# Neighbour sum on x itself, degrees through a small DMA, joined sums in a two-layer graph kernel

**Profile.** The page is one execution under the profiler, slowest core; times in us unless marked ns, Lnnn a source line. Parts: engine busy times, 40 slices in busy tenths (PEclk is TensorE's granted clock), DMA queues, the critical chain, the costliest instruction groups (busy, mean ns, idle before and its releaser), DMA issues.

```text
span 453.4 us, 10334 instructions
## 1 busy us (share of the span) xinstructions
PE 432.0 (95%) x3112; PEld 398.9 (88%) x3112; DVE 403.7 (89%) x1355; ACT 295.5 (65%) x715; POOL 209.6 (46%) x302
## 2 busy tenths in 40 slices
PE   2898999999999999999999999999999999999993
PEld 2777999999999999999999999999999999999992
DVE  2599899999999999999999999999999999999775
ACT  2565667666676766667676666767666777766572
POOL 1146444455554445555534555554455555445541
PEclk9999999999999999999999999999999999999998
DMA  7511112121212211131221212122111222210002
GB/s 166 101 48 47 48 48 62 52 66 59 69 46 69 69 44 61 57 69 46 69 69 43 65 55 69 46 69 69 49 60 54 69 51 65 71 48 23 25 26 69
DMA packets 38148, 27.13 MB, mean 60 GB/s; under 512 B 4208, under 2 KB 37616, under 8 KB 38128
## 3 DMA queue, kind: packets, MB, share of 16 engines
q1 hardware_dynamic: 38128, 26.89, 21.3%
HBM read 18.49 MB, written 8.39 MB: 59 GB/s over the span
## 4 chain that ended last, share of the span: by engine, by line
PE 79%; DVE 11%; issue 4%; ACT 2%; DMA 2%; POOL 1%; SPq 0%; DVEq 0%; POOLq 0%
PE bank L774 42%; PE bank L859 17%; PE bank L784 5%; PE bank L838 5%; PE bank L811 2%; PE bank L752 2%; PE bank L867 2%; DMA w_raw<-in_L_gnn_W_dram 2%; DVE picked L529 2%; PE bank L763 1%; PE bank L764 1%; ACT h L415 1%; DVE yb_low L582 1%; DVE stats L563 1%; DVE h_low L577 1%
## 5 line engine op out<-in xcount | busy, mean ns | idle before, releaser
L345 POOL TENSOR_TENSOR rstd<-veps,minus_half 128x2 f32<-128x2 f32 x64 | 44.9, 701 | 130.7 <-DVE veps L572 130.7
L415 ACT ACTIVATE h<-bank,b_col 128x256 f32<-128x256 f32 x128 | 53.5, 469 | 30.0 <-PE bank L774 30.0
L859 PE MATMUL bank<-w2c_high,h_high 128*128 128x258 f32 x256 | 68.4, 294 | 0.3 <-ACT h_high L419 0.3
L277 POOL TENSOR_TENSOR h_sq<-h_sq 128x256 f32<-128x256 f32 x62 | 44.5, 740 | 47.4 <-ACT h_sq L423 47.4
L859 PE MATMUL bank<-w2c_low,h_high 128*128 128x258 f32 x256 | 65.8, 283 | 0.0
L577 DVE TENSOR_TENSOR h_low<-h,h_high 128x512 fp32r<-128x512 f32 x64 | 44.3, 691 | 14.0 <-ACT h_high L419 12.2
L452 ACT ACTIVATE yb_high<-bank 128x256 fp32r<-128x256 f32 x64 | 24.5, 383 | 44.8 <-PE bank L774 44.8
L774 PE MATMUL bank<-u_t_high,w1t_high 128*128 128x256 f32 x256 | 50.7, 280 | 0.0
L774 PE MATMUL bank<-u_t_high,w1t_low 128*128 128x256 f32 x256 | 50.6, 279 | 0.0
L774 PE MATMUL bank<-u_t_low,w1t_high 128*128 128x256 f32 x256 | 50.5, 279 | 0.0
L859 PEld LDWEIGHTS bank<-w2c_high,h_high 128*128 128x128 f32 x256 | 48.7, 190 | 0.5 <-DVE q_sb L588 0.5
(11 more groups left out here) (102 smaller groups left out, 1191.7 us busy)
## 6 DMA issues: line engine op xcount, KB each, us to landing
x_sb<-in_x_dram SPq DMA_DIRECT2D x32, 256.0 KB, 4.5
out_dram<-out_sb SPq DMA_DIRECT2D x32, 256.0 KB, 2.2
adj_sb<-in_adj_dram SPq DMA_DIRECT2D x32, 128.0 KB, 2.1
hub_sb<-in_adj_dram SPq DMA_DIRECT2D x64, 64.0 KB, 4.1
w_raw<-in_L_gnn_W_dram SPq DMA_DIRECT2D x3, 512.0 KB, 4.4
b_rows<-in_L_gnn_b_dram SPq DMA_DIRECT2D x1, 128.0 KB, 4.2
b_col<-in_L_gnn_b_dram SPq DMA_DIRECT2D x1, 2.0 KB, 5.0
gamma_col<-in_L_gnn_gamma_dram SPq DMA_DIRECT2D x1, 2.0 KB, 5.7
```

The source lines that it names most:

```text
L277: ops.tensor_tensor(h_sq2[:, b], h_sq[:, 2 * b], h_sq[:, 2 * b + 1], ALU.add).then_inc(s_h_sq2, 1)
L345: nc.gpsimd.tensor_tensor(rstd, veps[:, :], minus_half[:, :], ALU.pow).then_inc(s_rstd, 1)
L415: nc.scalar.activation(h[:, m], z_banks(i, c)[b][:, (m % 2) * 2 * P:(m % 2 + 1) * 2 * P], ACT.Relu, bias=b1_col[:, m:m + 1]).then_inc(s_h, 1)
L859: mm(ps_q[g][:, 0:D + 2], h_split[part][:, m, g, :], w2c[other][:, m, :], start=((part, m, other) == (HIGH, 0, HIGH)), stop=((part, m) == ...
```

**Timings so far.**

| | before |
|---|---|
| time, median of 3 runs | 453.72 us (453.57 to 453.94) |
| the profiled execution's own time | 455.29 us |
| its span | 453.4 us |
| TensorE (PE) busy | 432.0 us, 95% |
| TensorE weight loads (PEld) busy | 398.9 us, 88% |
| VectorE (DVE) busy | 403.7 us, 89% |
| ScalarE (ACT) busy | 295.5 us, 65% |
| GpSimd (POOL) busy | 209.6 us, 46% |
| share of the chain that ended last | PE 79%, DVE 11%, issue 4%, ACT 2%, DMA 2%, POOL 1% |
| longest waits of VectorE on another engine | 12.2 us for ScalarE's high part of h, 31 times |
| mean granted TensorE clock | 0.997 |

**Task.**

```python
# per graph; x [128,256], adj [128,128], W [256,512]
deg = sum(adj, axis=-1)
agg = (adj @ x) / max(deg, 1e-6)
x   = layernorm(x + relu(concat([x, agg]) @ W.T))

H  = (adj != 0)
Dn = 1 / (H @ adj[0])            # 0 where the sum is not positive
Be = 1 / H.sum(axis=0)
conv(v, W, b) = Dn * (H @ (Be * (H.T @ (v @ W.T)))) + b
h  = layernorm(relu(conv(x, W1, b1))) * gamma + beta
x  = layernorm(x + conv(h, W2, b2) + x)
```

**Patch.**

- First layer: a new `mix_x` multiplies x by the turned adjacency, with out already turned (features on partitions); its high and low parts (`mix_t`) are a second left side of y, so x and mixed x each meet half of W in 256 columns, both graphs in one bank. `yb`, its split, and the split adjacency go.
- Degrees: edges are turned unscaled; Dn goes to DRAM and comes back spread over all partitions (`store_dn`, `spread_dn`), and `scale_g` on VectorE multiplies it in as G leaves PSUM.
- The masked row for Dn is formed on GpSimd (`pick`), and one row sum takes both degree sums.
- The ones-product of the squares (`h_sq`) now stands ahead of `move_u`; ScalarE squares each half of h right behind it.
- Sums over two graphs (`pre1`, `pre2`, `x1_b2`) are joined into one instruction each; the second norm's merge and shift come in the step of their sums.

```diff
+            def store_dn(i, c):
+                slot = c % 2
+                sp.wait_ge(s_dn, nth(i, c))
+                with nc.allow_non_contiguous_dma(reason="128 numbers of each graph"):
+                    sp.dma_start(dn_rows[slot].rearrange("g p -> p g"), dn[:, :]).then_inc(s_dn_row[slot], 16)
+            def spread_dn(i, c):
+                slot = c % 2
+                sp.wait_ge(s_dn_row[slot], loads(i, c))
+                row = dn_rows[slot:slot + 1].to_broadcast([P, 2, P])
+                sp.dma_start(dn_wide[:, slot], row).then_inc(s_dn_wide[slot], 16)
...
# GpSimd
+            def pick(i, c):
+                slot = c % 2
+                pool.wait_ge(s_adj_in[slot], 3 * loads(i, c))
+                pool.wait_ge(s_edges, nth(i, c))
+                nc.gpsimd.tensor_tensor(adj_sb[:, slot, 2:4], edges[:, slot], hub_sb[:, slot], ALU.mult)\
+                    .then_inc(s_picked, 1)
...
# ScalarE
-                nc.scalar.activation(adj_t_split[HIGH][:, c % 2], ps_adj_t, ACT.Copy).then_inc(s_adj_hi, 1)
-                nc.scalar.activation(edges_dn_t[:, :], ps_edn_t, ACT.Copy).then_inc(s_edn_t, 1)
...
+            def copy_mix_t(i, c):
+                act.wait_ge(s_mix_ps, nth(i, c))
+                if later(i, c, 1):
+                    act.wait_ge(s_y_ps, nth(i, c - 1))
+                nc.scalar.activation(mix_t[HIGH][:, :], ps_mix_t[:, :], ACT.Copy).then_inc(s_mix_hi, 1)
...
                     relu_h(i, c - 1, 0)
-                    relu_h(i, c - 1, 1)
                     square_h(0)
+                    relu_h(i, c - 1, 1)
                     square_h(1)
...
# VectorE
             def sum_adj(i, c):
-                nc.vector.tensor_reduce(sums[:, 0:2], a, AX.X, ALU.add).then_inc(s_sums, 1)
-                for g in range(2):
-                    nc.vector.scalar_tensor_tensor(
-                        out=picked[:, g], in0=adj_sb[:, slot, g], scalar=0.0, in1=hub_sb[:, slot, g],
-                        op0=ALU.not_equal, op1=ALU.mult, accum_out=sums[:, 2 + g:3 + g]).then_inc(s_sums, 1)
+                dve.wait_ge(s_picked, nth(i, c))
+                nc.vector.tensor_reduce(sums[:, :], adj_sb[:, c % 2], AX.X, ALU.add).then_inc(s_sums, 1)
...
-                nc.vector.tensor_tensor(edges_dn[:, :], edges[:, :], dn[:, :].unsqueeze(2).to_broadcast([P, 2, P]),
-                                        ALU.mult).then_inc(s_prep, 1)
+            def scale_g(i, c):
+                dve.wait_ge(s_g_ps, nth(i, c))
+                dve.wait_ge(s_dn_wide[c % 2], loads(i, c))
+                if later(i, c, 4):
+                    dve.wait_ge(s_f_ps, nth(i, c - 4, 2, 1))
+                nc.vector.tensor_tensor(g_sb[:, c % 4], ps_g.rearrange("p (g e) -> p g e", g=2), dn_wide[:, c % 2],
+                                        ALU.mult).then_inc(s_g, 1)
...
             def step(i, c):
-                if live(i, c):
-                    low_yb(i, c, 0)
+                if live(i, c + 1):
+                    sum_adj(i, c + 1)
+                    invert_sums(i, c + 1)
                 if live(i, c - 2):
                     scale_q(i, c - 2)
-                if live(i, c):
-                    low_yb(i, c, 1)
...
                 if live(i, c - 2) and not is_last(i, c - 1):
                     gather(i, c - 2, pre2[:, c % 2], stats2, s_pre2, s_stats2)
                 if live(i, c + 2):
+                    mark_edges(i, c + 2)
+                if live(i, c - 2) and not is_last(i, c - 1):
+                    merge(i, c - 2, stats2, mv2, veps2, s_mv2, s_veps2)
+                if live(i, c - 1) and not is_last(i, c - 1):
+                    spread_h(i, c - 1)
+                if live(i, c + 1):
+                    low_part(mix_t, ps_mix_t[:, :], s_mix_hi, s_mix_t, nth(i, c + 1))
+                if live(i, c - 2) and not is_last(i, c - 1):
+                    shift_mean(i, c - 2)
...
+                if live(i, c):
+                    low_part(u_t, ps_u_t[:, :], s_u_hi, s_u_t, nth(i, c))
...
# TensorE
+            def mix_x(i, c):
+                pe.wait_ge(s_adj_t, nth(i, c))
+                pe.wait_ge(s_x_t, nth(i, c))
+                for g in range(2):
+                    for k in range(KD):
+                        last = mm(ps_mix_t[:, (g * KD + k) * P:(g * KD + k + 1) * P],
+                                  x_sb[:, c % 2, g, k * P:(k + 1) * P], adj_t[:, g, :], start=True, stop=True)
+                last.then_inc(s_mix_ps, 1)
...
                     nc.tensor.transpose(ps_adj_t[:, g * P:(g + 1) * P], adj_n[:, g], ident[:, :])
-                    nc.tensor.transpose(ps_edn_t[:, g * P:(g + 1) * P], edges_dn[:, g], ident[:, :])
...
                     for g in range(2):
-                        last = product(ps_y[g][:, :], KD, lambda a, k: x_t[a][:, g, k, :], lambda b, k: wab[b][:, k, :])
-                        last.then_inc(s_y_ps, 1)
+                        product(ps_y[:, g], KD, lambda a, k: x_t[a][:, g, k, :], lambda b, k: wab[b][:, k, 0:D],
+                                first=(g == 0), final=False)
+                    pe.wait_ge(s_mix_t, nth(i, c))
+                    for g in range(2):
+                        last = product(ps_y[:, g], KD, lambda a, k: mix_t[a][:, g, k, :],
+                                       lambda b, k: wab[b][:, k, D:2 * D],
+                                       first=False, final=(g == 1))
+                    last.then_inc(s_y_ps, 1)
...
-                        product(ps_y[g][:, 0:D], 1, lambda a, k: adj_t_split[a][:, c % 2, g, :],
-                                lambda b, k: yb[b][:, g, :], added=True).then_inc(s_p_ps, 1)
...
-                if live(i, c) and not is_last(i, c):
-                    move_u(i, c)
+                if live(i, c + 1):
+                    mix_x(i, c + 1)
                 if live(i, c - 1):
                     pe.wait_ge(s_h_sq1, nth(i, c - 1))
                     for g in range(2):
                         last = mm(ps_q[g][:, STAT:STAT + 1], h_sq1[:, g, :], ones_col[:, 0:1], start=True, stop=True)
                     last.then_inc(s_q_ps, 1)
+                if live(i, c) and not is_last(i, c):
+                    move_u(i, c)
```

More of the change, by code:

```diff
@@ L86, in gnn_hypergraph_kernel @@
         dn = sb("dn", [P, 2])
-        picked = sb("picked", [P, 2, P])
-        edges = sb("edges", [P, 2, P], bf16)
+        dn_wide = sb("dn_wide", [P, 2, 2, P])
+        edges = sb("edges", [P, 2, 2, P], bf16)
         adj_n = sb("adj_n", [P, 2, P])
-        edges_dn = sb("edges_dn", [P, 2, P])
         adj_t = sb("adj_t", [P, 2, P])
-        adj_t_split = [sb(f"adj_t_{part}", [P, 2, 2, P], fp32r) for part in ("high", "low")]
-        edges_dn_t = sb("edges_dn_t", [P, 2, P])
+        edges_t = sb("edges_t", [P, 2, P])
         counts = sb("counts", [P, 2])
@@ L99, in gnn_hypergraph_kernel @@
         x_t = [sb(f"x_t_{part}", [P, 2, KD, P], fp32r) for part in ("high", "low")]
-        yb = [sb(f"yb_{part}", [P, 2, D], fp32r) for part in ("high", "low")]
+        mix_t = [sb(f"mix_t_{part}", [P, 2, KD, P], fp32r) for part in ("high", "low")]
         pre1 = sb("pre1", [P, 2, D])
@@ L166, in gnn_hypergraph_kernel @@
         s_dn = sem("dn_ready")
-        s_prep = sem("prep_ready")
+        s_edges = sem("edges_ready")
+        s_picked = sem("picked_ready")
+        s_dn_row = [sem(f"dn_row_written{i}") for i in range(2)]
+        s_dn_wide = [sem(f"dn_wide_in{i}") for i in range(2)]
         s_adj_ps = sem("adj_transposed")
@@ L311, in _ @@
             sp.dma_start(w2_raw[:, :, :], w2.rearrange("(b p) f -> p b f", p=P)).then_inc(s_w_in[2], 16)
+            store_dn(0, 0)
             load_adj(0, 2)
+            spread_dn(0, 0)
             def step(i, c):
+                if live(i, c - 3):
+                    sp.wait_ge(s_out, nth(i, c - 3, 2, 1))
+                    sp.dma_start(out_d[UNROLL * i + (c - 3)], out_sb[:, (c - 3) % 2]).then_inc(s_stored[(c - 3) % 2], 16)
+                if live(i, c + 1):
+                    store_dn(i, c + 1)
                 if live(i, c + 3):
@@ L345, in inverse_root, with add_b2 @@
                 nc.gpsimd.tensor_tensor(rstd, veps[:, :], minus_half[:, :], ALU.pow).then_inc(s_rstd, 1)
-            def low_part(low, full, high, s_low):
-                nc.gpsimd.tensor_tensor(low, full, high.bitcast(fp32), ALU.subtract).then_inc(s_low, 1)
+            def pick(i, c):
[4 more added lines that the diff above has]
+                    .then_inc(s_picked, 1)
             def widen(wide, col):
                 nc.gpsimd.tensor_copy(wide[:, :, :], col[:, :].unsqueeze(2).to_broadcast([P, KH, P])).then_inc(s_wide, 1)
-            def step(i, c):
-                if live(i, c):
[L357 to L362, removed]
+            def add_b2(i, c):
+                if is_step(i, c, 0):
+                    pool.wait_ge(s_b2_half, 1)
+                pool.wait_ge(s_x1, nth(i, c, 2, 1))
+                if later(i, c, 2):
+                    pool.wait_ge(s_pre2, nth(i, c - 2))
```

(189 more changed lines are left out.)

129 lines of the change are left out of this document (51 added, 78 removed).

**Outcome.** The edit cost 6.2% of the run time.

The changed kernel takes 481.77 us (median of four runs, 479.56 to 485.9) against 453.83 us before (453.57 to 454.29): a ratio of 1.0625, with a 95% interval of 1.0539 to 1.0711. It is 28 us slower. The profiled execution took 479.66 us, its span is 477.9 us, and its mean granted clock 0.980.

A forecast was written before the change was run, and what follows sets the result against it. TensorE was taken to set the pace at 13.17 us a step, with VectorE 89% full. Of 0.38 us less TensorE work a step, half was counted: 0.2 us, 6.5 us over 32 steps, giving 447 us (440 to 455).

The forecast's parts named there:

- The small stores and reloads of the degrees: Degrees' trip through DRAM: claimed to have a step's time to land and to hide, so no time was added for it.
- Start and end: The kernel before and after its steady steps: claimed to stay about as long as they were.
- TensorE loses 0.38 us of work a step: Steady step: neighbour product (1.06 us) and two transposes (0.22) go, new neighbour sum adds 0.90; net 0.38 us less.
- The loop through q: Steady step: next hidden product waits until VectorE scales q; VectorE's path 4.4 to 4.9 us against TensorE's 4.59, about even.
- the half of the gain: Steady step: because the wait for q looked about even, 0.2 us a step was forecast, 6.5 us over 32 steps.
- Strongest way to the other side: Steady step: VectorE's chain to q takes 0.5 us longer than TensorE's path, giving 457 us; slower had chance 0.22.

**Why the prediction was wrong.**

I forecast 447 us (440 to 455); 481.77 us were measured. **The main cause is the store of the degrees, 256 separate 4-byte numbers a step.** With that store alone added to the old kernel, nothing read back, it took 484.65 us (one run) instead of 453.59. With store and reload taken out of the changed kernel, and the degrees' factor with them, it took 462.26 us instead of 481.77. How these 19.5 us divide between store and reload was not measured.

- *"The small stores and reloads of the degrees have a step's time to land and should hide; start and end stay about as they are."* This step failed. I asked when the degrees are needed, and not what the store does to the transfers around it. For the degrees themselves it nearly held: a store of 8.73 us and its reload of 5.12 us took more than a step of 13.25 us, yet VectorE waited for the reload only twice, 4.4 us at the start and 0.2 us later. The load of x paid: in one step, issued 1.95 us after the store, it took 14.5 us to land instead of 4.5, TensorE stood 3.3 us, and it ran at a lower granted clock (0.82 over the next 2 us, then 0.50 over 2 more) before it was back at full speed. The out store has the same number of rows a step (256), each of 1 KB, and lands in 2.2 us before; so the number of pieces alone does not do it. Their size does, or that all 256 fall into one KB of DRAM; no run separates the two. The Trainium skill, DMA: Bandwidth & Descriptors, "Rules for kernel authors", warns that a non-contiguous last dimension turns into one descriptor per element; the traces agree: the store alone brings 8,704 more packets under 512 B, 272 a step for 256 numbers.
- *Start and end.* The first square sums came 5.6 us later. 3.9 us of that go with the round trip, which at the start is a bare chain of store (11.27 us), reload (5.19 us) and scaling. The end is 3.0 us longer whether or not the degrees travel; so that part belongs to the rest of the change, and no run took it apart.
- *TensorE loses 0.38 us of work a step.* The mechanism was right, the size too high: with store and reload out and q scaled ahead of the sums, the step fell from 13.17 to 12.94 us, 0.23 us. The 24 products of 256 columns took 2.94 us where the 12 of 512 took 2.89, as assumed.
- *The loop through q (the next hidden product may not overwrite its banks before VectorE has scaled q) "about even" at 4.4 to 4.9 us against TensorE's 4.59.* The mechanism was right and named, the half of the gain that I left it was not. Hidden products started 4.97 us after the square sums, where TensorE alone needed 4.63 to 4.64. That is 0.34 us a step of waiting, which ate the whole gain: the step was 13.25 us. With store and reload out, scaling q ahead of the sums brought 462.26 us down to 454.34.
- *Strongest way to the other side.* I gave that loop, at 457 us. It accounts for 7.9 us; store and reload, which I had dismissed in one sentence, for 19.5.

Sum, by medians: 481.77 less 19.5 for the round trip is 462.26; less 7.9 for q's place is 454.34. What the 0.23 us of the steady step then bring over the middle of the kernel (6.2 us between the first and last square sums) goes again in the start (2.0 us later) and the end (4.0 us longer), so that even without the degrees' round trip and with q first the kernel is level with the old one.

**What to carry to other kernels.**

A transfer that is small in bytes can hold up large ones: look at the size of its contiguous pieces, and at what lands late behind it, before saying that it hides. Scale where the numbers already lie, as the old kernel did, rather than write a column to DRAM number by number; turning it into a row on the chip is another way, which no run here tried. And when work leaves a full engine, follow each loop through shared buffers (here: the banks that hidden products and q share) in the new order; moving the scaling of q ahead of the sums was worth 7.9 us, more than the 6.5 us that the whole rearrangement was meant to bring.

**What the runs showed that I had not expected.**

- While the 4-byte stores were under way the DMA engines were nearly idle by the profile (0.02 to 0.12 of their time, 1 to 12 GB/s), and later moved 208 GB/s. With the store alone in the old kernel they moved nothing for over 4 us while TensorE still waited for x. A low DMA share here did not mean that a load would land soon.
- It did not matter much which queue held the stores: 481.77 us with SyncE's, 477.90 us with ScalarE's, though x was loaded by SyncE in both.
- Not every step suffered: most of the later ones kept 13.25 us, and TensorE no longer waited for x in them; the two steps of 18 us lay in the first 110 us. Why the store held x up more there, no run shows.
